# Last batch of a decoder layer: scatter counted by half batches, and another order of scores, norms, ranks and scatters

## What was changed

The scatters of tiles 0 and 1 and those of tiles 2 and 3 are counted on two semaphores, and the norm of a half waits only for its own. In the last batch VectorE computes two of the four groups of scores of tile 2 between the weighing and the sums of tiles 0 and 1, with the scores' throw-away output in `cl`. TensorE makes the queries of tile 3 earlier. VectorE takes the norm of the first half behind the maximum of the second, scores the experts of the first half ahead of the sums of the second, and places the first half's rows ahead of the values of tile 2. TensorE computes the first half's ranks after five of eight pairs of the values of tile 2. GpSimd issues four of the sixteen scatters left from the batch before behind the first half's norm.

```diff
-            sp.wait_ge(disp, 16 * B * NT * TOPK + 16)
+            sp.wait_ge(disp, 8 * B * NT * TOPK + 16)
+            sp.wait_ge(disp2, 8 * B * NT * TOPK + 16)
 # TensorE, alone
                 for t in tiles(FIRST):
                     latents(b, t, alone_in)
+                queries(b, 3, range(0, 2), 2)
                 values(b, 0, alone_in)
-                queries(b, 3, range(0, 2), 2)
+                queries(b, 3, range(2, H2 // HG), 2)
                 values(b, 1, alone_in)
-                queries(b, 3, range(2, H2 // HG), 2)
                 transpose_x2(b, FIRST, alone_in)
...
-                values(b, 2, alone_in)
+                values(b, 2, alone_in, range(0, 5))
                 ranks(b, FIRST, X2)
+                values(b, 2, alone_in, range(5, H2 // 2))
                 latents(b, 3, alone_in)
 # ScalarE, alone
+                softmax(b, REST)
                 transpose_x2(b, FIRST, alone_in)
-                softmax(b, REST)
 # VectorE
             def norm2(b, ts=ALL):
-                dve.wait_ge(disp, b * (16 * NT * TOPK) + 16)
+                if ts.start < NT // 2:
+                    dve.wait_ge(disp, b * (8 * NT * TOPK) + 16)
+                if ts.stop > NT // 2:
+                    dve.wait_ge(disp2, b * (8 * NT * TOPK) + 16)
 # VectorE, alone
                 for t in tiles(FIRST):
                     weigh(b, t)
+                dve.wait_ge(sm["pe_cT"], n(b, NT, 0))
+                scores(b, 2, range(0, 2), out=cl[:].rearrange("p s (i k) -> p s i k", k=KD))
+                dve.wait_ge(sm["dv_ttr"], n(b, 16, 10))
                 for t in tiles(FIRST):
                     latents(b, t)
-                scores(b, 2, weighed=2)
+                scores(b, 2, range(2, H2 // HG), weighed=2)
+                scores(b, 3, range(0, 2), weighed=2)
                 values(b, 0, alone_in)
                 norm2_stats(b, 0)
-                scores(b, 3, range(0, 2), weighed=2)
+                scores(b, 3, range(2, 3), weighed=2)
                 values(b, 1, alone_in)
                 norm2_stats(b, 1)
                 norm2_moments(b, FIRST)
-                scores(b, 3, range(2, 3), weighed=2)
-                norm2(b, FIRST)
                 scores(b, 3, range(3, 4), weighed=2)
                 maximum(b, REST)
+                norm2(b, FIRST)
                 softmax(b, REST)
                 for t in tiles(REST):
                     weigh(b, t)
+                scoring(b, FIRST)
                 for t in tiles(REST):
                     latents(b, t)
-                scoring(b, FIRST)
                 groups(b, FIRST)
                 choose(b, FIRST)
                 weights(b, FIRST)
+                places(b, FIRST, X2)
+                values(b, 2, alone_in)
+                norm2_stats(b, 2)
                 shared_up(b, 0)
-                values(b, 2, alone_in)
-                places(b, FIRST, X2)
-                norm2_stats(b, 2)
                 values(b, 3, alone_in)
 # GpSimd
-                        g.indirect_dma_start(rows, bass.IndirectOffsetOnAxis(ap=slot[:, t, i:i + 1], axis=0), stg[:, t, :], None).then_inc(disp, 16)
+                        g.indirect_dma_start(rows, bass.IndirectOffsetOnAxis(ap=slot[:, t, i:i + 1], axis=0), stg[:, t, :], None).then_inc(disp if t < NT // 2 else disp2, 16)
             def alone(b):
                 for t in tiles(FIRST):
                     weigh(b, t)
-                for t in tiles(REST):
-                    dispatch(b - 1, slice(t, t + 1))
+                dispatch(b - 1, slice(2, 3))
+                dispatch(b - 1, slice(3, 4), range(0, 4))
                 norm2(b, FIRST)
+                dispatch(b - 1, slice(3, 4), range(4, TOPK))
                 for t in tiles(REST):
                     weigh(b, t)
```

More of the change, by code:

```diff
@@ L271, in decoder_layer @@
         inputs_in = ((X0, X1), (X2, X3), (S3, S1), (S2, S0))
-        ld_w0, ld_bg, ld_wc, ld_w1, ld_w2, ld_in, st_fill, st_pad, st_blk, ld_tab, w_ld, ld_x, gath, disp = (
-            sem(s) for s in ("ld_w0", "ld_bg", "ld_wc", "ld_w1", "ld_w2", "ld_in", "st_fill", "st_pad", "st_blk", "ld_tab", "w_ld", "ld_x", "gath", "disp"))
+        ld_w0, ld_bg, ld_wc, ld_w1, ld_w2, ld_in, st_fill, st_pad, st_blk, ld_tab, w_ld, ld_x, gath, disp, disp2 = (
+            sem(s) for s in ("ld_w0", "ld_bg", "ld_wc", "ld_w1", "ld_w2", "ld_in", "st_fill", "st_pad", "st_blk", "ld_tab", "w_ld", "ld_x", "gath", "disp", "disp2"))
         COUNTED = ("pe_set pe_kcat pe_in pe_qT pe_kv pe_den pe_on pe_y pe_x1T pe_qc pe_Q pe_cT pe_o pe_x2T "
@@ L392, in _ @@
             sp.wait_ge(disp, 16)
+            sp.wait_ge(disp2, 16)
             def keys(a):
@@ L678, in latents, with values @@
                 tr(use[2][0:LAT, 0:P], kg[:, t, 0:LAT], ident[:]).then_inc(sm["pe_cT"], 1)
[L680 to L684, removed]
+            def values(b, t, use=second_in, pairs=range(H2 // 2)):
+                if pairs.start == 0:
+                    pe.wait_ge(sm["ac_cT"], n(b, NT, t + 1))
+                    if t >= 1:
+                        pe.wait_ge(sm["dv_x2p"], n(b, NT, t))
+                for i in pairs:
                     mm(use[3][:, 0:C], cT[t % 2][:, i, :], wo2[:, i, :], start=(i == 0), stop=False)
-                mm(use[3][:, 0:C], kv0T[t % 2][:], wsum[:], start=False, stop=True).then_inc(sm["pe_o"], 1)
+                if pairs.stop == H2 // 2:
+                    mm(use[3][:, 0:C], kv0T[t % 2][:], wsum[:], start=False, stop=True).then_inc(sm["pe_o"], 1)
             def transpose_x2(b, ts=ALL, use=second_in):
@@ L1296, in norm1, with scores @@
                 last.then_inc(sm["dv_x1"], 1)
-            def scores(b, t, groups=range(H2 // HG), weighed=0, use=None):
+            def scores(b, t, groups=range(H2 // HG), weighed=0, use=None, out=junk):
                 if t == 0:
@@ L1309, in scores @@
                             last = v.tensor_tensor_reduce(
-                                out=junk[:, g % 2, 2 * h + j, :], in0=(use or (X0, X1, X2, X3)[g])[:, h * KD:(h + 1) * KD], in1=dj[:, t, j, :],
+                                out=out[:, g % 2, 2 * h + j, :], in0=(use or (X0, X1, X2, X3)[g])[:, h * KD:(h + 1) * KD], in1=dj[:, t, j, :],
                                 scale=float(HD + ROPE) ** -0.5, scalar=0.0, op0=ALU.mult, op1=ALU.add,
@@ L1678, in _ @@
             po.wait_ge(sm["po_set"], 1 + CREDIT)
-            g.dma_start(table[LK + 2:LK + 3, 2 * KD:WIN * KD], zero[0:1, 0:KD]).then_inc(disp, 16)
+            g.dma_start(table[LK + 2:LK + 3, 2 * KD:2 * KD + LAT], zero[0:1, 0:LAT]).then_inc(disp, 16)
+            g.dma_start(table[LK + 2:LK + 3, 2 * KD + LAT:WIN * KD], zero[0:1, 0:ROPE]).then_inc(disp2, 16)
             for u in range(UB):
@@ L1819, in _ @@
             po.wait_ge(disp, 16)
+            po.wait_ge(disp2, 16)
             po.wait_ge(ld_w1, 8 * 16)
```

## The computation

```python
x = _layernorm(x + _L0_attn_ref(x, Wqkv, Wg, bg, Wp, bp))
x = _layernorm(x + _L0_xattn_ref(x, ctx_1024, itok, w_kv_comp, w_q_down, w_q_up, w_q_rope, w_k_up, w_k_rope, w_v_up, w_out))
x = _layernorm(x + _L0_ffn_ref(x, gate_w, gate_bias, Wg, Wu, Wd, Sg, Su, Sd))
# _L0_xattn_ref, the part that matters here
good = (k_idx <= q_seg) & (k_idx >= q_seg - LOOKBACK)      # LOOKBACK = 2
attn = softmax(where(good, scores, neg))
out = einsum('bhqk,bkhd->bqhd', attn, v).reshape(b, lq, H * HD) @ w_out
# _L0_ffn_ref
rw = _route(x, gate_w, gate_bias)                          # 8 of 64 experts
routed = einsum('eth,te->th', expert_out, rw)
out = routed + shared
```

## Baseline

| what | value |
|---|---|
| time, median of three runs | 983.45 us (982.12 to 984.23) |
| the profiled execution's own time | 978.37 us |
| its span in the profile | 976.5 us |
| granted TensorE clock, mean of the span | 0.919 |
| TensorE matmul (PE) busy | 823.7 us (84%) |
| VectorE (DVE) busy | 521.6 us (53%) |
| GpSimd (POOL) busy | 536.2 us (55%) |
| ScalarE (ACT) busy | 295.9 us (30%) |

### One profiled run, no edit

One profiled execution on the slowest core, in us unless ns is written; L12 is line 12 of the kernel. 1 busy time (PEld: TensorE's weight loads), 2 busy tenths in 40 slices (PEclk: granted clock), 3 DMA queues, 4 the chain that ended last, 5 costly groups with the idle time before them and its releaser, 6 DMA issues.

```text
span 976.5 us, 16907 instructions
## 1 busy us (share of the span) xinstructions
PE 823.7 (84%) x3643; PEld 577.0 (59%) x3644; DVE 521.6 (53%) x2625; ACT 295.9 (30%) x763; POOL 536.2 (55%) x511
## 2 busy tenths in 40 slices
PE   5869799897999498587649999999999998999950
PEld 2544466555655465355437777776677776777730
DVE  2255876697679857877623433443333343333336
ACT  2332132113221221011113444443344443444413
POOL 1430086477737773863744666665566665565644
PEclk9979899999999798877779999999999998999985
DMA  8659712241213127720354789988889897688677
GB/s 241 159 156 270 244 33 76 83 157 38 90 53 138 48 66 257 231 106 7 128 144 88 143 172 229 224 188 189 208 172 212 174 204 180 134 176 177 117 156 251
DMA packets 109616, 149.38 MB, mean 153 GB/s; under 512 B 14272, under 2 KB 89001, under 8 KB 109385
## 3 DMA queue, kind: packets, MB, share of 16 engines
q1 hardware_dynamic: 78025, 102.36, 36.4%
q0 software_dynamic: 30976, 46.09, 24.4%
q10 hardware_dynamic: 576, 0.52, 0.2%
HBM read 83.94 MB, written 64.99 MB: 153 GB/s over the span
## 4 chain that ended last, share of the span: by engine, by line
PE 51%; DVE 15%; issue 14%; POOL 10%; DMA 5%; SPq 2%; ACT 1%; DVEq 0%; ACTq 0%; POOLq 0%
PE bank L895 18%; PE bank L915 13%; POOL expert_rows L1783 6%; PE bank L685 4%; PE bank L888 3%; PE bank L908 3%; PE bank L568 3%; DVE p L1309 2%; DMA xg<-expert_rows 2%; DMA acc<-ye,tw 2%; POOL p L1774 2%; DVE cl L1352 1%; PE bank L677 1%; PE bank L701 1%; DMA fc<-acc 1%
## 5 line engine op out<-in xcount | busy, mean ns | idle before, releaser
L1831 POOL DMA_INDIRECT acc<-ye,tw x164 | 254.8, 1554 | 182.6 <-ACT ye L1171 109.0
L895 PE MATMUL bank<-wgu,xgT 128*128 x672 | 215.8, 465 | 0.0
L1783 POOL DMA_INDIRECT expert_rows<-stg,slot x128 | 125.0, 977 | 100.0 <-DVE slot L1426 61.6
L915 PE MATMUL bank<-wd,hT 88*128 x656 | 158.3, 385 | 0.0
L895 PEld LDWEIGHTS bank<-wgu,xgT 128*128 128x128 f32 x672 | 122.8, 193 | 54.4 <-issue 2.0
L915 PEld LDWEIGHTS bank<-wd,hT 88*128 88x128 f32 x656 | 120.4, 194 | 13.5
L1614 DVE TENSOR_TENSOR hh<-sg,bank 128x176 f32<-128x176 f32 x166 | 56.1, 338 | 130.2 <-ACT sg L1164 130.2
L1619 DVE COPY hT<-bank 88x256 f32<-88x256 f32 x166 | 62.4, 415 | 102.8 <-PE bank L908 102.7
L1309 DVE CUSTOM_DVE_ANT_0 p<-bank,dj 128x128 f32<-128x128 f32 x512 | 109.8, 286 | 7.7 <-PE bank L656 5.2
L1164 ACT ACTIVATE sg<-bank 128x176 f32<-128x176 f32 x166 | 52.6, 317 | 169.2 <-PE bank L895 169.2
L1171 ACT ACTIVATE ye<-bank,tw 128x256 f32<-128x256 f32 x164 | 77.2, 473 | 72.2 <-PE bank L915 36.8
(11 more groups left out here) (245 smaller groups left out, 1081.5 us busy)
## 6 DMA issues: line engine op xcount, KB each, us to landing
xg<-expert_rows SPq DMA_DIRECT2D x170, 160.5 KB, 2.9
wgu<-in_wgu SPq DMA_DIRECT2D x48, 352.0 KB
expert_rows<-pad SPq DMA_DIRECT2D x1, 10272.0 KB, 44.3
wd<-in_wd SPq DMA_DIRECT2D x48, 176.0 KB
wgu<-in_wgu SPq DMA_DIRECT2D x1, 5632.0 KB
acc<-zero SPq DMA_DIRECT2D x2, 2048.0 KB, 34.5
key_table<-kcs SPq DMA_DIRECT2D x12, 256.0 KB
wd<-in_wd SPq DMA_DIRECT2D x1, 2816.0 KB
```

Source lines behind the costliest of these rows:

```text
L895: last = mm(bank[u % 2][:, 0:2 * I_R], xgT[u][:, k, :], wgu[:, place[u], k, :].rearrange("p o i -> p (o i)"), start=(k == 0), stop=(k == K ...
L915: last = mm(bank[6 + u % 2][:, 0:C], hT[u % 2][:, i, :], wd[:, place[u], i, :].rearrange("p o c -> p (o c)"), start=(i == 0), stop=(i == 1))
L1783: g.indirect_dma_start(rows, bass.IndirectOffsetOnAxis(ap=slot[:, t, i:i + 1], axis=0), stg[:, t, :], None).then_inc(disp, 16)
L1831: g.indirect_dma_start(acc_all, bass.IndirectOffsetOnAxis(ap=tw[u][:, 0:1].bitcast(I32), axis=0), ye[u][:], None, compute_op=ALU.add).then ...
```

## A guess before measuring

GpSimd's scatters, waiting for slots, were taken to bound the last batch, then TensorE. Ranks 2.4 and 0.6 us, VectorE 1.5 us: slots some 4.5 us earlier, second norm about 4; 4 us off 983.45 gave 979.5 us, range 977.3 to 983.2.

## Measured

The edit hardly moved the run time (-0.36%).

Over 20 executions of each kernel the median is 977.87 us after the change and 981.42 us before. The ratio is 0.9964, with a 95% interval of 0.9949 to 0.9980: faster by 0.36%, about 3.5 us. The two profiled executions themselves differ by only 0.3 us of span (976.5 and 976.2 us), because the expert loop ran longer in the one after the change: from its first row loads to the end it took 470.3 us before and 473.4 us after. The gain has to be read ahead of that loop, and the total has to come from the repeated runs.

A forecast was written before the change was run, and what follows sets the result against it.

The forecast's parts named there:

- GpSimd's scatters set the end: Last batch: GpSimd's scatters, waiting for both halves' slots, delay the experts' first row loads; behind those TensorE is bound.
- The ranks' earlier place: TensorE, tile 2: first half's ranks behind ten value passes, not sixteen, come about 2.4 us earlier, closing pass 0.6 us more.
- VectorE's filled idle time and earlier scoring of the experts: VectorE: moved scores fill 1.86 us of idle time, experts are scored ahead of the sums; 1.5 us for both.
- What was set against it: Two costs: TensorE's queries (1.99 us) delay values; four scatters behind the first norm use up GpSimd's idle time.
- TensorE's queries ahead of the values of tiles 0 and 1: TensorE: two groups of queries, 1.99 us, now delay the values of tiles 0 and 1.
- The four scatters behind the first norm: GpSimd: about 5 us of scatters use up 5.99 us idle before the weighing, which hardly starts sooner.
- The first slots 4.5 us and the second norm 4 us earlier: GpSimd: first half's slots some 4.5 us earlier; second norm about 4 us, until the values of tile 3 bind it.
- The sum: Whole kernel: 4 us off 983.45 us, giving 979.5 us.
- The way to a slower end: Scores and product slow each other, first norm delayed, weighing at about 444 us: end 2 us later, 985.5 us; slower 0.12.

## Review

### Why the prediction was right, and where its terms were not

**The main cause.** The gain of 0.36% (3.5 us of 981.42 us, interval 0.20 to 0.51%) comes from one part: TensorE makes the ranks of tiles 0 and 1, from which VectorE computes the slots of GpSimd's scatters, after five of eight pairs of the values of tile 2, and VectorE places those rows ahead of these values. With this part alone on the kernel before, GpSimd's last scatter came 91.11 us behind its first weighing, as with the complete change (91.12 us; before 94.20 us), and the ratio was 0.9944 (0.9918 to 0.9970). With only this part taken out of the change, the distance was 94.00 us and the ratio 1.0003 (0.9987 to 1.0020).

**GpSimd's scatters set the end: right.** The prediction said that the last 32 scatters, held up by the first half's slots and then by the second half's, delay the experts' first row loads. The last scatter came 3.64 us earlier and those loads 3.44 us earlier.

**The ranks' earlier place, 2.4 us for six passes and 0.6 us for the closing pass: right, a little large.** From the first value pass to the ranks 6.96 us became 4.40 us, so 2.56 us. The closing pass did give 0.63 us; the six passes, priced at the mean of 0.40 us, gave 1.9 us. After the change the ten passes that stay ahead took 0.46 us each and the six that went behind 0.28 us: the granted clock was 0.50 over the ten (450.4 to 454.8 us) and 0.94 over the rest (455.2 to 457.4 us), so the cheap passes were those that moved.

**VectorE's filled idle time and earlier scoring of the experts, 1.5 us: this step failed.** It brought nothing to the slots. VectorE did get ahead: its products of tiles 2 and 3 ended 32.43 us behind the first weighing, before it was 36.00 us. But the scoring of the first half, 5.3 us long there, now stood ahead of the sums, and TensorE got the first sum at 38.95 us, before it was 38.89 us. The choice of experts came 3 us sooner, but VectorE then waited 3.39 us for the ranks. With the ranks' part alone on the kernel before, without the earlier scoring, VectorE waited 0.37 us for the ranks and the last scatter came as soon (91.11 us). The time went from one wait into another on an engine that did not set the end.

**What was set against it: half right.** The forecast named two costs and took nothing off its sum for them. TensorE's queries ahead of the values of tiles 0 and 1 were priced at 1.99 us; the values of tile 1 came 1.53 us later behind the first weighing. The four scatters behind the first norm were counted as time that only fills a gap. They do more: with all sixteen scatters of the batch before put ahead of that norm, GpSimd's product ran beside VectorE's and stretched it from 2.36 to 4.06 us. The first half's first scatter then came 0.69 us and the last 1.06 us later. All these terms together, the failed one too, came to 0.2 us: that is the difference between 94.00 us (the change without the ranks' part) and 94.20 us (before).

**The first slots 4.5 us and the second norm 4 us earlier: too large.** Both moved by 2.9 us, of which 0.56 us were there when the stretch began. The prediction had the second norm move until the values of tile 3 bind it; here it still came behind six scatters, and the values bind only from there on. With the ranks behind two pairs GpSimd waited 2.41 us for the moments made from those values, and the last scatter gained 0.29 us more in the trace.

**A term that was missed: 0.7 us.** From the second norm to the second half's first scatter, 14.93 us became 14.22 us. TensorE waited 5.02 us ahead of the second half's transposes before and 2.79 us after; over the transposes and logits its granted clock was 0.50 before (470.4 to 473.7 us) and 0.81 after (467.5 to 470.1 us), that is the lower of two levels (1.2 and 2.4 GHz) all through and then a mix of both, and the two groups together took 2.20 instead of 3.09 us. This gain came with the ranks' place: with that part alone the same way took 14.22 us and TensorE's wait 2.78 us, with only that part taken out 14.93 and 5.01 us. The length of the wait does not tell the clock by itself: with all sixteen scatters of the batch before ahead of the first norm the wait was 2.88 us and the clock 0.67. Little is left here: GpSimd's idle time ahead of the second half's first scatter fell from 1.17 to 0.45 us, and scatters back to back stand 0.30 us apart.

**The sum.** Four us off 983.45 us, the median of three runs, were forecast (979.5 us), and 3.5 us off 981.42 us, the median of twenty, were measured (977.87 us), so the time lies where it was forecast. In part that is luck, as the terms compensated: the slots' 4.5 us were really 2.33 us within the stretch, and 0.71 us came behind the second norm, with a clock that was not in the sum. The way to a slower end had the moved scores and GpSimd's product slow each other, the queries delay the first norm, and the four scatters push the weighing of tiles 2 and 3 to about 444 us. Only the second of these came: the product took 3.89 us with the scores beside it and 3.89 us without, the first norm came 0.50 us later behind the first weighing (25.37 us), and the weighing of tiles 2 and 3 began at 440.09 us (440.48 us before).

**Still open:** whether the gain of the ranks behind two pairs is real in time, as its ratio to the kernel before was 0.9987 (0.9965 to 1.0010); and whether the counts by halves do anything in the batches before the last. That first weighing began at 408.50 and 408.68 us in the two traces with one count and at 405.81 to 407.94 us in the four with two, but each is one execution, and the ratio of 1.0003 without the ranks' part leaves room for little more than 0.1%.

### What to carry to other kernels

On an engine that works in order, look for the short instruction that another engine's long queue hangs on, and put it into the middle of the long group ahead of it. Stop when the wait behind it passes to someone else: here the ranks behind five pairs of eight brought 3 us, and behind two only 0.3 us more in the trace and nothing that the timed runs show. Filling idle time earned nothing here, as the engine that sets the end did not wait for what came sooner. A change of many parts is best read by putting its parts in and out singly, by a distance between two events in the trace.

### What the runs showed of the hardware

What VectorE and GpSimd lose beside each other goes by the instruction and by where its operands lie. Two products on each engine, with all operands in SBUF, took 2.36 us on VectorE and 3.90 us on GpSimd when apart. Side by side they took 4.06 and 5.78 us, and the pair was through in 436.92 + 5.78 - 436.87 = 5.83 us, hardly less than one after the other (6.26 us). A scalar addition on 128x128 values took VectorE 1.92 us beside GpSimd's product and 0.21 us alone, an addition of two such tensors 0.91 and 0.29 us. A reciprocal of the same values took 0.95 us either way, and the scores, which read one operand from PSUM, kept their 0.28 us each beside such a product. The Trainium skill, "SBUF — State Buffer", section "SBUF: two separate sides", says that VectorE and GpSimd share one pair of ports as an exclusive lock, taken by VectorE only in its two-port modes or with two SBUF inputs; the trace agrees for the products (4.06 us) and the scores (0.28 us), and for the scalar addition (1.92 us) if that ran in a two-port mode, which no row here tells.
